# Double-buffered weight folding, and causal attention in 256-query blocks with a two-group pipeline

**Trace summary.** One profiled execution on the slowest core, in us unless ns is written; L12 is line 12 of the kernel. 1 busy time (PEld: TensorE's weight loads), 2 busy tenths in 40 slices (PEclk: granted clock), 3 DMA queues, 4 the chain that ended last, 5 costly groups with the idle time before them and its releaser, 6 DMA issues.

```text
span 5609.1 us, 55739 instructions; the slowest of 8 cores (5577.1 to 5609.1 us)
## 1 busy us (share of the span) xinstructions
PE 2867.7 (51%) x17238; PEld 1333.2 (24%) x17302; DVE 1573.7 (28%) x3733; ACT 1591.2 (28%) x1846; POOL 365.8 (7%) x256
## 2 busy tenths in 40 slices
PE   2357506365555535357713675153755554353575
PEld 0134102123233221024201341021332332211341
DVE  2221226622322223211212212266223223132212
ACT  1107213214344330105311072132143443201062
POOL 0000005600000000000000000066000000000000
PEclk8565557776656557565555655576765655575655
DMA  3210140030010012210142101301201000212102
GB/s 94 47 30 1 25 84 29 30 70 16 16 31 16 16 31 47 51 30 1 34 136 48 28 1 29 81 31 36 62 16 31 16 16 19 49 29 47 30 2 79
DMA packets 354706, 208.03 MB, mean 37 GB/s; under 512 B 291670, under 2 KB 300118, under 8 KB 354418
## 3 DMA queue, kind: packets, MB, share of 16 engines
q1 hardware_dynamic: 332402, 160.41, 11.1%
q0 software_dynamic: 22016, 44.05, 4.6%
HBM read 114.20 MB, written 79.76 MB: 35 GB/s over the span
## 4 chain that ended last, share of the span: by engine, by line
PE 32%; DVE 24%; ACT 16%; DMA 12%; issue 10%; SPq 2%; DVEq 1%; ACTq 1%; POOL 0%; POOLq 0%
ACT big_b L899 8%; ACT pt L569 5%; PE pw L878 5%; DMA lnx_d<-qk_bf 4%; PE pw L456 3%; PE pw L589 3%; PE pw L923 2%; PE pw L335 2%; DVE stats L318 2%; PE pw L500 2%; PE pw L642 2%; PE pw L734 2%; PE pw L1018 2%; PE pw L557 2%; SPq L202 2%
## 5 line engine op out<-in xcount | busy, mean ns | idle before, releaser
L899 ACT ACTIVATE big_b<-pw,c 128x1024 bf16<-128x1024 f32 x640 | 712.6, 1113 | 901.3 <-PE pw L888 581.5
L569 ACT ACTIVATE pt<-pw 128x1024 bf16<-128x1024 f32 x512 | 523.8, 1023 | 927.8 <-PE pw L557 904.0
L878 PE MATMUL pw<-qk_strm 64*128 64x512 bf16 x1280 | 446.4, 541 | 592.5 <-ACT big_b L899 560.5
L711 PE MATMUL pw<-big_b,reg_a 128*128 128x512 bf16 x1002 | 280.7, 444 | 518.8 <-DMA big_b<-attn_wkT 320.9
L923 PE MATMUL pw<-vstrips,big_b 128*128 128x129 bf16 x4352 | 463.1, 286 | 161.1 <-DVE zstrip L972 86.1
L923 PEld LDWEIGHTS pw<-vstrips,big_b 128*128 128x128 bf16 x4352 | 395.3, 131 | 278.1 <-issue 278.1
L335 PE MATMUL pw<-scr,c 128*1 128x512 f32 x128 | 119.3, 1034 | 580.3 <-DVE qk_bf L333 580.3
L320 ACT ACTIVATE scr<-x_res 128x1024 f32<-128x1024 f32 x96 | 101.4, 1057 | 1093.7 <-DMA lnx_d<-qk_bf 584.6
L589 PE MATMUL pw<-vstrips,pt 128*128 128x65 bf16 x4096 | 307.3, 240 | 155.0 <-ACT pt L569 97.8
L589 PEld LDWEIGHTS pw<-vstrips,pt 128*128 128x128 bf16 x4096 | 237.1, 125 | 357.8 <-issue 357.8
L946 DVE RECIPROCAL stats<-pw 128x2 f32<-128x2 f32 x64 | 10.9, 170 | 1105.6 <-PE pw L923 1034.0
(11 more groups left out here) (168 smaller groups left out, 3056.5 us busy)
## 6 DMA issues: line engine op xcount, KB each, us to landing
lnx_d<-qk_bf SPq DMA_DIRECT2D x96, 256.0 KB
x_res<-x SPq DMA_DIRECT2D x2, 8192.0 KB
y<-x_res SPq DMA_DIRECT2D x2, 8192.0 KB
vstrips<-vhat_d SPq DMA_DIRECT2D x16, 516.0 KB
big_b<-ffn_wqT POOLq DMA_DIRECT2D x4, 2048.0 KB, 15.4
big_b<-ffn_wkT POOLq DMA_DIRECT2D x4, 2048.0 KB, 13.8
big_b<-ffn_wvT POOLq DMA_DIRECT2D x4, 2048.0 KB, 13.6
zhat_d<-zstrip SPq DMA_DIRECT2D x16, 512.0 KB
```

Source lines behind the costliest of these rows:

```text
L569: P.act(lambda e, pw=pw, g=g: e.activation(out=self.pt[:, (g % 2) * 1024:(g % 2) * 1024 + 1024], in_=pw[:, 0:1024], func=AF.Exp, scale=0.125))
L711: P.pe(lambda e, tt=tt, fc=fc, half=half, bank=bank, wb=wb: e.matmul(bank[:, 0:512], self.reg_a[:, fc * S + tt * 128:fc * S + (tt + 1) * 128],
L878: stop=(not my_diag), last=overall_last: e.matmul(pw[:, ki * 512:(ki + 1) * 512], kT[hi * 64:(hi + 1) * 64, kt * 128:(kt + 1) * 128], qT[h ...
L899: P.act(lambda e, pw=pw, hi=hi, g=g: e.activation(out=self.big_b[:, (g % 2) * 2048 + hi * 1024: (g % 2) * 2048 + (hi + 1) * 1024], in_=pw[ ...
```

**Starting point.**

| what | value |
|---|---|
| time, median of 2 runs | 5614.79 us (5614.74 to 5614.83) |
| profiled execution, time and span | 5610.6 us, 5609.1 us |
| granted TensorE clock, mean of a core | 0.606 to 0.612 |
| busy PE, VectorE, ScalarE | 2867.7, 1573.7, 1591.2 us |
| L899, causal exponential, 128x1024 | 640 times, 1113 ns each |
| L923, causal AV matmul, 128x129 | 4352 times, 286 ns each |
| L569, ffn exponential, 128x1024 | 512 times, 1023 ns each |
| L456, folding matmul, 128x256 | 768 times, 414 ns each |

**Computes.**

```python
x = x + 0.5 * ffn(layernorm(x))
x = x + attn(layernorm(x))
x = x + 0.5 * ffn(layernorm(x))

def ffn(x):    # 16 heads of 64, the 4 best by a router are used, gates g
    Q, K, V = ((x @ W + b)[top 4 heads] * g for W, b in (q, k, v))
    return softmax(Q @ K.T / 8) @ V @ Wo + bo
def attn(x):   # 8 pairs of heads of 64, values of 128
    q, k = rotary(rmsnorm(x @ Wq.T)), rotary(rmsnorm(x @ Wk.T))
    a = softmax(causal(q @ k.T / 8))
    out = (a[:, 0] - lam * a[:, 1]) @ v
    return (layernorm(out) * (1 - LAMBDA_INIT)) @ Wproj.T
```

**Change tried.** Folding goes to two PSUM banks in turn. In the second ffn of each element the key weight is loaded ahead beside the query weight, and the value weight while the key weight is folded; the first ffn keeps its loads. The ffn attention writes its exponentials into four buffers in `big_b`, no longer two in `pt`. The causal attention takes 256 queries at a time, with one 1024-column score tile for a group (both heads), two such tiles and four exponential buffers in turn, two pairs of AV banks in turn, scores issued two groups ahead, and the statistics of a query tile directly in its fixup.

```diff
-    def emit_wfold(self, wi, bias_name, bias_slot):
+    def emit_wfold(self, wi, bias_name, bias_slot, slot=0):
...
-        wb = self.big_b[:, 0:NC * D]
+        wb = self.big_b[:, slot * NC * D:(slot + 1) * NC * D]
+        ev = [0, 0]
         for fs in range(NC):
+            bank = self.pb[2 + fs % 2]
+            P.wait("pe", self.DVE, ev[fs % 2])
...
-            P.wait("pe", self.DVE, dv)
+            ev[fs % 2] = self.DVE.n
+        P.wait("pe", self.DVE, self.DVE.n)
...
# emit_ffn_attn
-                    P.wait("act", self.PE, av_ms.get(g % 2, 0))
+                    P.wait("act", self.PE, av_ms.get(g % 4, 0))
...
-                        out=self.pt[:, (g % 2) * 1024:(g % 2) * 1024 + 1024],
+                        out=self.big_b[:, (g % 4) * 1024:(g % 4) * 1024 + 1024],
...
# emit_ffn
+        P.dma("gps", self.big_b[:, NC * D:2 * NC * D].rearrange("p (c f) -> p c f", f=D),
+              self.w["ffn_wkT"].rearrange("(c p) f -> p c f", p=128))
         self.emit_router(b, ci)
         P.wait_q("pe", "gps")
-        self.emit_wfold(0, "ffn_bq", 0)
+        self.emit_wfold(0, "ffn_bq", 0, slot=0)
         P.wait("gps", self.PE, self.PE.n)
+        P.dma("gps", self.big_b[:, 0:NC * D].rearrange("p (c f) -> p c f", f=D),
+              self.w["ffn_wvT"].rearrange("(c p) f -> p c f", p=128))
+        self.emit_wfold(1, "ffn_bk", 2, slot=1)
         P.wait_q("pe", "gps")
...
# emit_attn_core
-            for qb in range(4):
-                obs = (self.pwide[0], self.pwide[1])
-                nkt = 4 * qb + 4
+            for qh in range(8):
+                o = qh % 2
+                obs = (self.pb[2 * o], self.pb[2 * o + 1])
+                nkt = 2 * qh + 2
...
-                    P.wait("pe", self.ACT, exp_last[0])
+                    P.wait("pe", self.ACT, exp_ms[g % 2])
...
+                    pw = self.pbig[g % 2]
                     P.wait("act", self.PE, pe_ms)
-                    P.wait("act", self.PE, av_pt_ms[g % 2])
-                    for hi in range(2):
-                        pw = self.pwide[2 + hi]
-                        P.act(lambda e, pw=pw, hi=hi, g=g: e.activation(
-                            out=self.big_b[:, (g % 2) * 2048 + hi * 1024:
-                                           (g % 2) * 2048 + (hi + 1) * 1024],
-                            in_=pw[:, 0:1024], func=AF.Exp, scale=0.125, bias=self.neg8_col))
+                    P.wait("act", self.PE, av_ms.get(("pt", g % 4), 0))
+                    P.act(lambda e, pw=pw, g=g: e.activation(
+                        out=self.big_b[:, (g % 4) * 1024:(g % 4) * 1024 + 1024],
+                        in_=pw[:, 0:1024], func=AF.Exp, scale=0.125, bias=self.neg8_col))
...
-                    if oput[0][0] == 0:
-                        P.wait("pe", self.DVE, fixup_ms[0])
+                    if oput[0] == 0:
+                        P.wait("pe", self.DVE, fixup_ms[o])
...
+                G = ngroups
                 sc_ms = {0: emit_scores(0)}
+                if G > 1:
+                    sc_ms[1] = emit_scores(1)
                 e_ms = {0: emit_exp(0, sc_ms[0])}
                 pe_av = 0
-                for g in range(ngroups):
-                    if g + 1 < ngroups:
-                        sc_ms[g + 1] = emit_scores(g + 1)
+                for g in range(G):
+                    if g + 1 < G:
                         e_ms[g + 1] = emit_exp(g + 1, sc_ms[g + 1])
                     pe_av = emit_av(g, e_ms[g])
+                    if g + 2 < G:
+                        sc_ms[g + 2] = emit_scores(g + 2)
...
-            for qt in range(NT):
-                zraw = self.zstrip[:, 2048 + qt * 128: 2048 + (qt + 1) * 128]
-                P.dve(lambda e, zraw=zraw: e.bn_stats(st[:, 136:142], zraw))
-                P.dve(lambda e, qt=qt: e.bn_aggr(st[:, 192 + 2 * qt:194 + 2 * qt], st[:, 136:142]))
+                    P.dve(lambda e, zraw=zraw: e.bn_stats(st[:, 136:142], zraw))
+                    P.dve(lambda e, qt=qt: e.bn_aggr(st[:, 192 + 2 * qt:194 + 2 * qt], st[:, 136:142]))
+                fixup_ms[o] = self.DVE.n
```

More of the change, by code:

```diff
@@ L448, in emit_router @@
         self.tap(f"G_{b}_{ci}", self.gsel[:, 0:2048])
-    def emit_wfold(self, wi, bias_name, bias_slot):
+    def emit_wfold(self, wi, bias_name, bias_slot, slot=0):
         P = self
         base = wi * NC * 256
-        wb = self.big_b[:, 0:NC * D]
+        wb = self.big_b[:, slot * NC * D:(slot + 1) * NC * D]
+        ev = [0, 0]
         for fs in range(NC):
+            bank = self.pb[2 + fs % 2]
+            P.wait("pe", self.DVE, ev[fs % 2])
             for mc in range(NC):
-                P.pe(lambda e, fs=fs, mc=mc: e.matmul(
-                    self.pb[2][:, 0:256],
+                P.pe(lambda e, fs=fs, mc=mc, bank=bank: e.matmul(
+                    bank[:, 0:256],
                     wb[:, mc * D + fs * 128: mc * D + (fs + 1) * 128],
@@ L461, in emit_wfold @@
             P.wait("dve", self.PE, self.PE.n)
-            dv = P.dve(lambda e, fs=fs: e.tensor_copy(
-                self.wsel[:, base + fs * 256: base + (fs + 1) * 256], self.pb[2][:, 0:256]))
-            P.wait("pe", self.DVE, dv)
+            P.dve(lambda e, fs=fs, bank=bank: e.tensor_copy(
+                self.wsel[:, base + fs * 256: base + (fs + 1) * 256], bank[:, 0:256]))
+            ev[fs % 2] = self.DVE.n
+        P.wait("pe", self.DVE, self.DVE.n)
         brow = self.scr2[0:1, 0:1024]
@@ L590, in emit_av @@
                                     ob[:, qi * 65:(qi + 1) * 65],
-                                    self.pt[:, (g % 2) * 1024 + hi * 512 + ki * 256 + qi * 128:
-                                            (g % 2) * 1024 + hi * 512 + ki * 256 + (qi + 1) * 128],
+                                    self.big_b[:, (g % 4) * 1024 + hi * 512 + ki * 256 + qi * 128:
+                                               (g % 4) * 1024 + hi * 512 + ki * 256 + (qi + 1) * 128],
                                     self.vstrips[:, h * 1040 + kt * 65: h * 1040 + (kt + 1) * 65],
                                     start=first, stop=last), inc=last)
-                    av_ms[g % 2] = self.PE.n
+                    av_ms[g % 4] = self.PE.n
                     return self.PE.n
@@ L662, in emit_ffn @@
         self.emit_ln(b, with_router=True, tag=f"ffn{ci}_{b}")
-        P.dma("gps", self.big_b[:, 0:NC * D].rearrange("p (c f) -> p c f", f=D), self.w["ffn_wqT"].rearrange("(c p) f -> p c f", p=128))
+        P.dma("gps", self.big_b[:, 0:NC * D].rearrange("p (c f) -> p c f", f=D),
+              self.w["ffn_wqT"].rearrange("(c p) f -> p c f", p=128))
+        P.dma("gps", self.big_b[:, NC * D:2 * NC * D].rearrange("p (c f) -> p c f", f=D),
+              self.w["ffn_wkT"].rearrange("(c p) f -> p c f", p=128))
         self.emit_router(b, ci)
         P.wait_q("pe", "gps")
-        self.emit_wfold(0, "ffn_bq", 0)
+        self.emit_wfold(0, "ffn_bq", 0, slot=0)
         P.wait("gps", self.PE, self.PE.n)
-        P.dma("gps", self.big_b[:, 0:NC * D].rearrange("p (c f) -> p c f", f=D), self.w["ffn_wkT"].rearrange("(c p) f -> p c f", p=128))
+        P.dma("gps", self.big_b[:, 0:NC * D].rearrange("p (c f) -> p c f", f=D),
+              self.w["ffn_wvT"].rearrange("(c p) f -> p c f", p=128))
+        self.emit_wfold(1, "ffn_bk", 2, slot=1)
         P.wait_q("pe", "gps")
[L670 to L674, removed]
+        self.emit_wfold(2, "ffn_bv", 4, slot=0)
         self.tap(f"wsel_{b}_{ci}", self.wsel[:, :])
@@ L833, in emit_attn_core @@
         pe_after_pair = {}
-        fixup_ms = [0]
-        exp_last = [0]
-        av_pt_ms = [0, 0]
+        fixup_ms = [0, 0]
+        exp_ms = [0, 0]
+        av_ms = {}
         store_ms = None
-        OQ = (0, 129, 512, 641)
         for p in range(NH):
@@ L849, in emit_attn_core @@
             first_fix_of_pair = True
-            for qb in range(4):
-                obs = (self.pwide[0], self.pwide[1])
-                nkt = 4 * qb + 4
+            for qh in range(8):
+                o = qh % 2
+                obs = (self.pb[2 * o], self.pb[2 * o + 1])
+                oput = [0, 0]
+                nkt = 2 * qh + 2
                 ngroups = nkt // 2
-                n_out = [[0, 0], [0, 0]]
+                n_out = [0, 0]
                 for kt in range(nkt):
[L856 to L860, removed]
+                    for qi in range(2):
+                        if 2 * qh + qi >= kt:
+                            n_out[0] += 1
+                            n_out[1] += 1
@@ L862, in emit_scores @@
                 def emit_scores(g):
                     kts = (2 * g, 2 * g + 1)
+                    pw = self.pbig[g % 2]
+                    P.wait("pe", self.ACT, exp_ms[g % 2])
                     diag = [(ki, qi) for ki, kt in enumerate(kts)
-                            for qi in range(4) if 4 * qb + qi == kt]
-                    P.wait("pe", self.ACT, exp_last[0])
-                    last_hi_ki = None
-                    plan = []
```

(87 more changed lines are left out.)

**Outcome.** New time over old: 0.8818, so faster.

| | before | after |
|---|---|---|
| time, median, us | 5615.57 (5613.56 to 5639.98) | 4962.69 (4932.38 to 4989.73) |
| ratio, 95% interval | 1 | 0.8818 [0.8789, 0.8847] |
| granted TensorE clock, mean of a core, profiled execution | 0.606 to 0.612 | 0.643 to 0.648 |

The kernel takes 11.8% less time by the ratio; the medians differ by 653 us. The executions of the kernel after that took 4932 to 4943 us had a mean granted clock of about 0.656, those of 4963 to 4990 us one of about 0.64 to 0.65 on one die (four of the eight cores) or on both, and the profiled one (4969.9 us) is of the second kind.

The account below looks back on a forecast made before the run. The prediction held that most of the change lies in the causal attention, where TensorE and ScalarE take turns. Gains of about 430 us there, 63 in folding and 57 from loads ahead led to 5065 us, range 4940 to 5180.

Parts of the forecast that it names:

- the causal attention: All 16 causal pairs a core: about 27 us gained on each pair, 430 us in all.
- the fold's banks: Folding: two PSUM banks save the eviction wait of 0.75 us in 7 of 8 rounds, 12 times, about 63 us.
- the loads ahead: Second ffns: weight loads issued ahead hide waits of 15 and 14 us in two ffns, about 57 us.
- The time of a pair of heads: Causal attention, store to store: 107.7 us before, 70 to 82 after, taken as 80.
- the pair's end: Causal attention, last fixup through normalisation and store to next first fixup: about 21 us, the first two blocks running under it.
- The ffn attention: Its four exponential buffers bring nothing, since its exponentials already wait for scores issued behind the AV in question.
- The way to the other side: Causal attention: groups do not overlap, 36 at about 3.3 us, pair some 140 us, kernel about 6000 us; chance of slower 0.02.

**Why the prediction was right, and which term was off.**

The main cause of the gain is the causal attention: put alone into the kernel before, it took 5118.85 us against 5621.6, a gain of 9.0% out of the 11.8% of the whole change. It got there by letting TensorE and ScalarE work at the same time, inside a block of queries and across block changes.

**The total: right, in part by luck.** The prediction was 5065 us (4940 to 5180), from gains of 430 us in the causal attention, 63 by the fold's banks and 57 by the loads ahead; measured were 4962.69 us. In the two traces these three terms were 495, 140 and 53 us. By an estimate from the medians their sum of 688 us would have given about 4927 us, below the range; the time came out inside because some 47 us (in the profiled execution, 4969.9 us; the shortest took 4932.4) were lost in other stages, for which the prediction had no term.

**The time of a pair of heads: right.** The prediction took 107.7 us a pair before and 80 after. Of these, about 21 us were for the pair's end (last fixup, normalisation, store, first fixup of the next pair), and the rest mostly for 33 further groups of 256 keys at 1.2 us, where ScalarE sets the pace, to 1.55 us, where TensorE at its low clock does. Measured: 77.2 us a pair, 22 us for the pair's end, groups of 1.19 us where the granted clock was 1.00 (five exponentials in 5.96 us) and of 1.52 us where it was 0.50. The gain of 27 us a pair was 30 in the trace, and 495 us for the stage and not 430. The 80 us stand near the upper end of the prediction's own 70 to 82, which has all 33 groups at the low clock; the mean granted clock over the stage was 0.68 and 0.71 in the two elements (before 0.59 and 0.60), so part of the groups ran at the full clock.

Three parts of the rewrite were taken back one at a time, each with the others kept. With the scores of a group issued only after the exponential of the group just before, the kernel took 5236.33 us, 274 us more. With one pair of PSUM banks for the product with the values, so that each block waits for the fixup before it, it took 5291.06 us, 328 us more. With the statistics at the pair's end it took 5097.1 us, 134 us more. All three are set against the 4962.69 us of the kernel after, which was measured at another time; the kernel before took 5615.57 us then and 5620.36 to 5621.6 us beside these, so that costs some 6 us. Together the three are more than the 495 us of the stage, so they must not be added. The smaller blocks, which save 64 exponentials (71 us of ScalarE), were not tried by themselves, nor was the share of the clock in the stage set apart from that of the overlap.

**The fold's banks: mis-sized.** The prediction said that folding saves the eviction wait of 0.75 us in 7 of 8 rounds of 12 folds, 63 us. The step that failed is to price the gap by its own length. In the trace a fold fell from 20.9 to 9 to 10 us, some 140 us in all, and with the two banks alone the kernel was 2.1% faster (88 to 148 us by the interval). Before, the clock granted in a fold was 0.50, the lower of the two levels (1.2 GHz), and a matmul showed 421 ns in the median. After, 0.69 to 0.84 was granted over a fold, so the higher level (2.4 GHz) for part of it: evictions come every 1.7 us in the first rounds and every 0.9 us from the third or fourth on, and the median matmul was 273 ns. That the gap held the clock down, and was not just lost time, is shown by a run that kept one bank and the wait and put six useless matmuls behind each round: TensorE did 75% more work in the fold, its clock there rose to 0.86, and the kernel got faster by 0.8% [0.6%, 1.1%].

The Trainium skill, page "TensorE: Matmul & The Clock Gate", Part 1, puts it so: "the default state is throttled, and activity releases the throttle". The trace agrees: 421 ns a matmul with the gaps, 273 ns without. The same page of the Trainium skill, section "A second HAM failure mode: psum-queue depth-cycling", describes short idles between groups of matmuls that make the clock go up and down; here the clock did not go up at all (0.50 over the fold, the shortest folding matmul of the kernel before showing 369 ns), and a second bank cured it.

**The loads ahead: right, by subtraction.** The prediction took the waits for two weights, 15 and 14 us, out of each second ffn, about 57 us. By the two traces it was 53 us: the folding stages of the second ffns, with the loads ahead, became 59.9 and 63.1 us shorter, and the first ffns, with the banks alone, 69.9 us together. The loads were not run by themselves.

**The ffn attention: nothing, as predicted.** The prediction gave its four exponential buffers no gain. From the value projection to the store of the attention's output the four passes took 211.0 to 211.8 us before and 209.9 to 215.5 us after; the two longer ones (213.9 and 215.5) follow the projections at a lower clock that are told of below. In a pass of the kernel before, all the idle time of ScalarE ahead of an exponential (64 waits) ended with scores and none with a buffer that came free. The buffers were not run by themselves either.

**The way to the other side did not happen.** The prediction's strongest rival supposed that the groups of a short block do not overlap, that a pair takes 140 us and the kernel about 6000. Even with the score overlap taken away a pair took 93.7 us (655.8 us for seven) and the kernel 5236 us.

**What the sum left out.** Of the 47 us that were lost elsewhere, some 32 lie in stretches with dense projections at a lower granted clock: the causal value projection of the first element at 0.82 and not 0.96 (66.7 us for 57.7), the query and key projections of two of the four ffns at 0.77 and 0.78 and not 0.93 and 0.95. Inside such a stretch the granted clock stands between the two levels. From 1115 to 1150 us of its own time, in the middle of that value projection, each core was granted either 0.81 (four cores) or 1.00 (four); the lines are of core 1 and core 2 of the kernel after, and over the whole projection a 128x512 matmul showed 436 ns in the median on core 1 and 379 ns on core 2:

```profile
1115.00:1150.00 35.00, 35.00 (x135) 14.50 (x134) 12.32 (x26) 0.00 (x0) 0.00 (x0) 0.81 0.16 61
1115.00:1150.00 35.00, 34.84 (x161) 15.84 (x162) 14.82 (x32) 0.00 (x0) 0.00 (x0) 1.00 0.20 76
```

In the profiled execution of the kernel before, all eight cores were at 0.99 to 1.00 in the middle of the same projection. Why is left open. The kernel with the old folding and the new causal attention shows it in the value projection of its second element (64.7 us at 0.85), and the kernel that has only the two banks, with the old causal attention, in the first ffn's query and key projections (34.8 us at 0.79). So it does not take both halves of the change, nor one of them in particular.

**What to carry to other kernels.**

A gap of TensorE between short rounds costs more than its length where it keeps the clock low: read the granted clock of the stretch, and price the round at the matmul time that an undisturbed stretch of the same trace shows. Give a producer and a consumer two tiles in each direction (here the score tiles and the banks for the product with the values) before you add buffers that nobody waits for; then see what ends the block change, and move work from there to engines' idle time inside the block.

**What was not expected of the hardware.**

- Six extra matmuls in each round of eight made the fold faster: 16.5 us where it took 20.9, with the clock granted at 0.86 and not 0.50.
- A wait of 0.48 us in a group of 2.08 us went with a granted clock of 0.50 over 730 us of the causal attention, where without it 0.68 was granted and groups took 1.2 us in places. The one changed line that put the wait there cost 274 us.
- The same projection, with the same instructions, was granted 0.79 to 0.82 on four cores and 0.95 to 0.97 on the other four in one execution.
